# Delta-rule layer of a two-layer decoder: rounds in 64-row blocks, tile by tile, with the recurrence started after tile 0

## The chip, the cores and the metric

The kernel is one program on the 8 cores of one Trainium2 chip (two dies of four). Each core computes 128 of the 1024 output rows: it gets its sequence turned so that its own tile stands last, computes layer 0 and the delta rule over all 512 rows, and exchanges nothing with the others. The metric is the device time in microseconds of the slowest core, one launch.

## What is computed

Two decoder layers over a batch of 2 sequences of 512 rows of 128. Layer 0 is a small attention, a cross attention over 77 context rows and a mixture of experts; layer 1 is a delta-rule attention, a cross attention and another mixture of experts. The change touches the delta rule alone. In recurrent form it is, per head (4 heads, keys of 32, values of 64), for each row i of the sequence:

```
S = S + k_i beta_i (v_i - S^T k_i)^T        # state, 32 x 64
o_i = S^T q_i
```

with q and k made unit length (q also scaled by 32^-0.5) and beta a sigmoid; o is divided by its root mean square per head and projected back to 128. A core needs the state at the end of each chunk and the outputs of its last tile alone. For rows that lie behind its own tile in the true sequence `beta` is set to zero, so they leave the state as it is.

## The kernel before

Everything is written out by hand: five engine programs (`block.tensor`, `block.vector`, `block.scalar`, `block.gpsimd`, `block.sync`), each run in program order, tied by semaphores (`wait_ge`, `then_inc`). Nothing reorders them.

The 512 rows are HT = 4 tiles of 128, each tile CT = 4 chunks of CH = 32 rows, NC = 16 chunks in all. Rows lie on the partitions. Within a chunk the delta rule needs the inverse of a unit lower triangular 32x32 matrix per head. VectorE inverts the two 16-row halves of all 64 matrices (`inv_a`, `inv_x`), transposes the result back (L1228) and multiplies it by `d_pair` into `d_X` (L1230), the block-diagonal inverse. `d_L`, written by ScalarE out of the Gram matrices, holds the coupling of the lower half of a chunk to the upper one. Then TensorE solves in three rounds, each with 4 heads x 4 chunks = 16 matmuls for each tile, on the array's diagonal 32x32 blocks (`in_chunks`, L1649): first (`d_X` times the right-hand sides `d_r`), taken (`d_L` times that), solved (`d_X` times that, on top of first). After each round the tile is copied from PSUM (`ps`), tiles 0 and 1 by ScalarE (L727, L730), 2 and 3 by VectorE (L1238, L1241). The solution falls into `d_u` (64 values per head) and `d_w` (32 keys per head).

From `d_w` come the chunk transitions `d_m` (L1675, 64 matmuls of 32x32, evicted by L739 and L1248) and the transposed last tile `d_wT`. Then the recurrence: for n = 1 to 14, four matmuls of `d_m` with the state `d_S` (L1713, a step), VectorE adds the old state (L1257), and TensorE waits for `d_state` before the next step. The new contribution of a later chunk (`d_new`, L1684) is issued behind each step, for the last tile also `d_against_state` (L1695). `keep_warm` (L1352) issues matmuls on a constant, whose results nobody reads, to fill the rest of a slot: three of 256 columns up to the last tile, two after. Behind the last step come the outputs (L1730), their squares, a power on GpSimd (`root`, L430: GpSimd waits for `v_ready`, VectorE for `v_root`), the output projection (L1743) and the accumulation by VectorE (L1278), a norm, and a transposition (L1346) that begins the cross attention: its query is transposed at L1758, its scores are L1762.

Beside this the weights of layer 1's experts are prepared, one expert e after another: ScalarE makes a half-precision copy (`high_f`, L533) and a scaled one (`scale_f`, L540, which increments `f_scaled`), and for e = 4 to 8 GpSimd subtracts the two (L499). In GpSimd's program these five subtractions stand ahead of the root of the delta rule:

```
            for e in range(BY_DVE_F, NE):
                pool.wait_ge(s("f_scaled"), e - BY_DVE_F + 1)
...
            root(GH, rt[:, 0, 0:GH], rt[:, 2, 0:GH])
```

## Time and profile before

| | |
|---|---|
| median of 3 runs | 222.52 us (221.72 to 223.12) |
| profiled execution | 221.22 us, slowest core's span 219.4 us |
| spans of the eight cores | 209.8 to 219.4 us |
| TensorE / VectorE / ScalarE / GpSimd busy, slowest core | 92 / 61 / 59 / 30% |

### The profile page before, as it was taken

What the parts mean: (1) busy time and instruction counts of PE and PEld (TensorE: products, weight loads), DVE (VectorE), ACT (ScalarE), POOL (GpSimd) and SP (SyncE); (2) the same over time, 40 slices, a digit from 0 to 9 for tenths busy, and PEclk for the clock granted to TensorE, in tenths of its full rate; (3) what the DMA queues carried; (4) which work ended last, traced back from release to release, by engine and by line L of the source; (5) the groups of instructions that cost most, each with busy time, mean ns of one, the idle gap of its engine ahead of it and who ended that gap; (6) DMA issues with size and microseconds to landing.
All of it is one profiled execution on the core that took longest, in us unless ns stands there. A gap on an engine that the chain in (4) does not pass through costs nothing.

```text
span 219.4 us, 5809 instructions; the slowest of 8 cores (209.8 to 219.4 us)
## 1 busy us (share of the span) xinstructions
PE 201.2 (92%) x2422; PEld 139.3 (63%) x2422; DVE 132.9 (61%) x394; ACT 129.2 (59%) x277; POOL 66.7 (30%) x57
## 2 busy tenths in 40 slices
PE   7999999798699999999999998998899998979982
PEld 2438975676674577777779467496545553847881
DVE  2725977866737595979899879923111134145974
ACT  2036889987342999989999966831710031504460
POOL 7300004999920000000100105299650012001561
PEclk9999999999889999999999999999855579999999
DMA  4999996003292000203033000000000000000000
GB/s 123 230 355 344 236 336 196 7 0 108 73 267 93 0 3 0 86 26 100 12 110 108 1 3 4 0 7 3 6 0 3 3 0 0 3 0 0 3 4 13
DMA packets 7379, 15.73 MB, mean 72 GB/s; under 512 B 1955, under 2 KB 4235, under 8 KB 7256
## 3 DMA queue, kind: packets, MB, share of 16 engines
q1 hardware_dynamic: 7352, 15.35, 23.2%
q8 instruction: 19, 0.31, 0.6%
q14 instruction: 8, 0.07, 0.1%
HBM read 15.28 MB, written 0.07 MB: 70 GB/s over the span
## 4 chain that ended last, share of the span: by engine, by line
PE 67%; POOL 10%; DVE 10%; ACT 7%; issue 4%; POOLq 0%; DVEq 0%; ACTq 0%
PE ps L1352 14%; PE ps L1549 11%; PE ps L1536 11%; POOL arena L436 5%; PE ps L1649 4%; POOL cwf L448 3%; PE ps L1713 2%; PE ps L1346 2%; ACT arena L722 2%; PE ps L1419 2%; POOL arena L443 2%; ACT arena L604 2%; PE ps L1802 1%; PE ps L1684 1%; PE ps L1632 1%
## 5 line engine op out<-in xcount | busy, mean ns | idle before, releaser
L1352 PE MATMUL ps<-warm 128*128 128x512 f16 (+1 forms) x212 | 54.6, 402 | 1.2 <-DVE warm L993 1.2
L1352 PEld LDWEIGHTS ps<-warm 128*128 128x128 f16 x212 | 20.9, 106 | 22.6 <-issue 6.7
L430 POOL TENSOR_TENSOR rt<-rt,minus_half 128x1 f32<-128x1 f32 (+2 forms) x9 | 6.8, 753 | 80.5 <-DVE rt L1114 44.1
L1097 DVE SCALAR_TENSOR_TENSOR arena<-hid,arena 128x512 f16<-128x512 f32 x36 | 23.5, 688 | 6.1 <-ACT arena L658 6.0
L1549 PEld LDWEIGHTS ps<-cwf,arena 128*128 128x128 f16 x432 | 24.8, 98 | 1.9
L1549 PE MATMUL ps<-cwf,arena 128*128 128x128 f16 x432 | 25.4, 219 | 0.0
L653 ACT ACTIVATE hid<-ps,fb 128x512 f32<-128x512 f32 x36 | 24.0, 690 | 2.3 <-PE ps L1536 2.2
L1536 PE MATMUL ps<-arena,cwf 128*128 128x512 f16 x108 | 24.8, 379 | 0.0
L436 POOL TENSOR_TENSOR arena<-arena,sm 128x616 f32<-128x616 f32 x8 | 13.6, 1698 | 28.1 <-DVE sm L1060 28.0
L658 ACT ACTIVATE arena<-hid 128x512 f16<-128x512 f32 x36 | 21.8, 637 | 0.0
L1536 PEld LDWEIGHTS ps<-arena,cwf 128*128 128x128 f16 x108 | 10.3, 98 | 11.2
L604 ACT ACTIVATE arena<-ps,sm 128x77 f32<-128x77 f32 x64 | 14.9, 386 | 0.5 <-DVE sm L1055 0.5
L1491 PE MATMUL ps<-arena 128*128 128x128 f32 (+1 forms) x80 | 11.2, 293 | 2.9 <-DVE arena L1051 2.9
L1257 DVE TENSOR_TENSOR arena<-ps,arena 128x64 f32<-128x64 f32 x14 | 3.1, 224 | 16.3 <-PE ps L1713 16.3
L1491 PEld LDWEIGHTS ps<-arena 128*128 128x128 f32 (+1 forms) x80 | 10.4, 204 | 3.7 <-DVE arena L1051 3.4
L1086 DVE SCALAR_TENSOR_TENSOR pre<-ps,comb,pre 128x128 f32<-128x128 f32 x40 | 11.7, 342 | 1.2 <-PE ps L1549 0.8
L499 POOL TENSOR_TENSOR arena<-arena 128x1152 f16<-128x1152 f32 x5 | 11.7, 2365 | 1.7 <-ACT arena L540 1.7
L749 ACT ACTIVATE arena<-ps 128x128 f32<-128x128 f32 x2 | 0.6, 278 | 18.6 <-PE ps L1730 18.6
L1802 PE MATMUL ps<-hid,arena 128*128 128x128 f16 x162 | 10.5, 219 | 0.9 <-DVE hid L1320 0.9
L1447 PE MATMUL ps<-arena,xT 128*128 128x308 f32 x32 | 10.6, 421 | 0.0
L533 ACT ACTIVATE arena<-arena 128x1152 f16<-128x1152 f32 x9 | 10.4, 1156 | 0.0
L1802 PEld LDWEIGHTS ps<-hid,arena 128*128 128x128 f16 x162 | 9.4, 98 | 1.5 <-DVE hid L1320 1.2
(293 smaller groups left out, 365.0 us busy)
## 6 DMA issues: line engine op xcount, KB each, us to landing
arena<-in_fw SPq DMA_DIRECT2D x9, 576.0 KB, 4.5
...
```

What stands on the lines that cost most here:

```text
L436: nc.gpsimd.tensor_tensor(unit(u), unit(u), per_head(u, B_RS).unsqueeze(2).to_broadcast([P, UH, CTX]), ALU.mult).then_inc(s("b_prob"), 1)
L499: nc.gpsimd.tensor_tensor(fw[:, 1, e, :], f_stage[:, e % FSLOTS, :], fw[:, 0, e, :], ALU.subtract).then_inc(s("f_split_pool"), 1)
L604: ins = nc.scalar.activation(unit(u)[:, j, :], score_ps(u)[:, j // UC, j % UC, :], ACT.Exp, bias=per_head(u, B_MAX)[:, j:j + 1])
L653: nc.scalar.activation(hid[:, g % 2, c, :], ps[:, c, :], ACT.Gelu_apprx_tanh, bias=fb1[:, g, c:c + 1], scale=1.0 / (XS * WS)).then_inc(s(" ...
L658: nc.scalar.activation(hp[:, g % 2, 0, c - 1, :], hid[:, g % 2, c - 1, :], ACT.Copy, scale=HS).then_inc(s("c_high"), 1)
L1086: ins = nc.vector.scalar_tensor_tensor(pre[:, t, :], y, by, pre[:, t, :], ALU.mult, ALU.add)
L1097: nc.vector.scalar_tensor_tensor(hp[:, g % 2, 1, c, :], hid[:, g % 2, c, :], HS, hp[:, g % 2, 0, c, :], ALU.mult, ALU.subtract).then_inc(s ...
L1352: mm(ps[:, bank, at:at + w], warm[:, 0:128], warm[:, 0:w], start=start, stop=True, skip_group_check=not start)
L1491: ins = mm(ps[:, Y_BANK[t], 0:128], b_pT[0:w, k, :], b_vo[0:w, k, :], start=(k == 0), stop=(k == XK - 1))
L1536: ins = mm(ps[:, c, :], cw[:, p, g, 128 * c:128 * c + 128], xs[:, q, :], start=(i == 0), stop=(i == 2))
L1549: ins = mm(ps[:, 4 + g % 2, 128 * t:128 * t + 128], hp[:, g % 2, p, c, 128 * t:128 * t + 128], cw[:, q, g, F0 + D * c:F0 + D * c + D], sta ...
L1802: ins = mm(ps[:, 2 + 2 * (g % 2) + up, P * c:P * c + P], fw[:, p, g, o:o + P], f_xs[:, q, :], start=(i == 0 and c == 0), stop=(i == 2), sk ...
```

## The change

The rounds work on 64-row blocks: `d_X` and `d_L` get twice the columns, with zeros in the halves that couple different chunks (`d_four`, `low_par`, `parity`), and `in_pairs` issues 4 heads x 2 blocks = 8 matmuls for a tile. The rounds go tile by tile. VectorE scales `d_X` for one tile at a time and itself evicts tile 0 (`d_tile0`); ScalarE evicts tiles 1 to 3 and every chunk's transition, each in an instruction of its own. TensorE starts the recurrence after tile 0 is solved; tile 3's rounds, most of tile 2's, and the transitions of later chunks are issued in the slots behind the steps, in place of warm matmuls. `u` and `w` stay together in `d_uw`. The states' PSUM banks are three in place of four. On ScalarE `high_f` and `scale_f` of e = 7 and 8 stand at other places, `scale_f(8)` behind the Exp table.

The diff, cut to its core; removed lines that the listing above shows are partly left out.

```diff
-        SB = (4, 5, 6, 7)
-        AHEAD = 4
+        SB = (6, 7, 5)
+        AHEAD = 3
+        R2_BANK = (4, 5, 4, 4)
...
-            nc.gpsimd.memset(d_L[:, :, 0:HB], 0.0)
+            nc.gpsimd.memset(d_L, 0.0)
...
+            pair = sm[:, 192:224].rearrange("p (a m) -> p a m", a=2)
+            nc.gpsimd.tensor_tensor(d_four, pair.unsqueeze(1).to_broadcast([P, 2, 2, NM]),
+                                    parity[:, :].unsqueeze(2).unsqueeze(3).to_broadcast([P, 2, 2, NM]),
+                                    ALU.mult).then_inc(s("d_four"), 1)
+            pool.wait_ge(s("d_half"), HT)
             pool.wait_ge(s("d_pt"), 1)
             nc.gpsimd.tensor_tensor(d_P, d_P, tab("low_incl").unsqueeze(1).to_broadcast([P, GH, CH]),
...
-            nc.scalar.activation(d_L.rearrange("p (h t) i -> p h t i", h=GH)[:, :, :, HB:CH],
-                                 ps[:, 0:GH, :].rearrange("p h (t j) -> p h t j", t=HT)[:, :, :, HB:CH],
-                                 ACT.Copy, scale=tab("low16")[:, CH - 1:CH]).then_inc(s("d_lower"), 1)
+            act.wait_ge(s("d_zero"), 3)
+            act.wait_ge(s("d_pair"), 2)
+            for w in range(2):
+                nc.scalar.activation(d_L.rearrange("p (h t) i -> p h t i", h=GH)[:, :, :, CH * w + HB:CH * w + CH],
+                                     ps[:, 0:GH, :].rearrange("p h (t j) -> p h t j", t=HT)[:, :, :, HB:CH],
+                                     ACT.Copy, scale=low_par[:, w:w + 1]).then_inc(s("d_lower"), 1)
...
-            ins.then_inc(s("d_r"), 1)
-            for t in range(2):
+                ins.then_inc(s("d_r"), 1)
+            def first(t):
                 act.wait_ge(s("d_first_ps"), t + 1)
                 nc.scalar.activation(d_vb[:, t, :], ps[:, t, 0:GH * 96], ACT.Copy).then_inc(s("d_first_act"), 1)
-            for t in range(2):
+            def taken(t):
                 act.wait_ge(s("d_taken_ps"), t + 1)
-                nc.scalar.activation(d_g[:, t, :], ps[:, 4 + t, 0:GH * 96], ACT.Copy).then_inc(s("d_taken_act"), 1)
-            act.wait_ge(s("d_uw_ps"), 2)
...
+                nc.scalar.activation(d_g[:, t, :], ps[:, R2_BANK[t], 0:GH * 96], ACT.Copy).then_inc(s("d_taken_act"), 1)
+            def solved(t):
+                act.wait_ge(s("d_uw_ps"), t + 1)
+                nc.scalar.activation(d_uw[:, t].rearrange("p h w -> p (h w)"), ps[:, t, 0:GH * 96],
+                                     ACT.Copy).then_inc(s("d_uw"), 1)
+            def transition(n):
+                act.wait_ge(s("d_mt"), n)
+                nc.scalar.activation(d_m[:, n, :], ps[:, (n + 1) % 2, 384:384 + GK], ACT.Copy, scale=-1.0).then_inc(
+                    s("d_m"), 1)
+            first(1)
+            taken(1)
+            first(2)
+            solved(1)
+            transition(1)
+            transition(2)
+            taken(2)
+            transition(3)
+            transition(4)
+            first(3)
+            transition(5)
+            solved(2)
+            transition(6)
+            transition(7)
+            taken(3)
+            transition(8)
+            transition(9)
+            transition(10)
+            solved(3)
+            nc.scalar.activation(d_wo, ps[:, OT, 0:GH * 96].rearrange("p (h w) -> p h w", h=GH)[:, :, GV:96],
+                                 ACT.Copy).then_inc(s("d_uw"), 1)
+            transition(11)
             act.wait_ge(s("d_wT_ps"), 1)
...
-            for e in (7, 8):
-                high_f(e)
-                scale_f(e)
+            nc.scalar.activation(d_wT, ps[:, OT, 0:P], ACT.Copy).then_inc(s("d_wT"), 1)
+            transition(12)
+            high_f(7)
+            transition(13)
+            transition(14)
+            scale_f(7)
+            high_f(8)
...
             table(ACT.Exp)
+            scale_f(8)
...
-            link(nc.vector.tensor_scalar(half_of[:, 1:2], low, 1.0, None, ALU.add))
+            nc.vector.tensor_scalar(half_of[:, 1:2], low, 1.0, None, ALU.add)
+            link(nc.vector.tensor_reduce(parity[:, :], ident[:, :].rearrange("p (c q k) -> p q c k", q=2, k=CH),
+                                         AX.XY, ALU.add))
+            link(nc.vector.tensor_tensor(low_par[:, :], parity[:, :], low.to_broadcast([P, 2]), ALU.mult))
...
-            nc.vector.tensor_tensor(d_X.rearrange("p m (a j) -> p a m j", a=2), inv_back,
-                                    sm[:, 192:224].rearrange("p (a m) -> p a m", a=2).unsqueeze(3).to_broadcast(
-                                        [P, 2, NM, HB]), ALU.mult).then_inc(s("d_half"), 1)
+            dve.wait_ge(s("d_four"), 1)
+            def scaled(t):
+                for a in range(2):
+                    ins = nc.vector.tensor_tensor(
+                        d_X.rearrange("p (h t) (q a j) -> p t a h q j", t=HT, q=2, a=2)[:, t, a],
+                        inv_back.rearrange("p a (h t) j -> p t a h j", t=HT)[:, t, a].unsqueeze(2).to_broadcast(
+                            [P, GH, 2, HB]),
+                        d_four.rearrange("p q a (h t) -> p t a h q", t=HT)[:, t, a].unsqueeze(3).to_broadcast(
+                            [P, GH, 2, HB]), ALU.mult)
+                ins.then_inc(s("d_half"), 1)
+            scaled(0)
+            scaled(1)
+            scaled(2)
+            dve.wait_ge(s("d_first_ps"), 1)
+            nc.vector.tensor_copy(d_vb[:, 0, :], ps[:, 0, 0:GH * 96]).then_inc(s("d_tile0"), 1)
+            scaled(3)
             dve.wait_ge(s("d_sq"), 2)
...
+            dve.wait_ge(s("d_taken_ps"), 1)
+            nc.vector.tensor_copy(d_g[:, 0, :], ps[:, R2_BANK[0], 0:GH * 96]).then_inc(s("d_tile0"), 1)
+            dve.wait_ge(s("d_uw_ps"), 1)
+            nc.vector.tensor_copy(d_uw[:, 0].rearrange("p h w -> p (h w)"), ps[:, 0, 0:GH * 96]).then_inc(s("d_tile0"), 1)
...
-            pe.wait_ge(s("d_r"), 1)
             pe.wait_ge(s("d_pt"), 1)
-            pe.wait_ge(s("d_half"), 1)
-            pe.wait_ge(s("d_lower"), 1)
...
+            pe.wait_ge(s("d_lower"), 2)
+            def in_pairs(out, left, right, heads, start, stop):
+                for h in heads:
+                    for c in range(CT // 2):
+                        q = slice(2 * CH * c, 2 * CH * c + 2 * CH)
                         ins = mm(out[q, 96 * h:96 * h + 96], left(h)[q, :], right[q, 96 * h:96 * h + 96],
-                                 start=start(h), stop=stop, tile_position=(CH * c, CH * c), skip_group_check=True)
+                                 start=start(h), stop=stop, tile_position=(2 * CH * c, 2 * CH * c),
+                                 skip_group_check=True)
                 return ins
...
-            keep_warm(W[17], 7)
-            pe.wait_ge(s("d_uw"), 2)
-            nc.tensor.transpose(ps[:, 4, 0:128], d_w[:, OT, :], ident[:, :]).then_inc(s("d_wT_ps"), 1)
...
+            EACH, LOW, HIGH = range(GH), range(GH // 2), range(GH // 2, GH)
+            def first(t, heads=EACH):
+                pe.wait_ge(s("d_r"), t + 1)
+                pe.wait_ge(s("d_half"), t + 1)
+                ins = in_pairs(ps[:, t, :], lambda h: d_X[:, HT * h + t, :], d_r[:, t].rearrange("p h w -> p (h w)"),
+                               heads, lambda h: h == 0, False)
+                if heads[-1] == GH - 1:
+                    ins.then_inc(s("d_first_ps"), 1)
+            def evicted(t, stage):
+                if t == 0:
+                    pe.wait_ge(s("d_tile0"), ("d_first_act", "d_taken_act", "d_uw").index(stage) + 1)
+                else:
+                    pe.wait_ge(s(stage), t)
+            def taken(t, heads=EACH):
+                evicted(t, "d_first_act")
+                ins = in_pairs(ps[:, R2_BANK[t], :], lambda h: d_L[:, HT * h + t, :], d_vb[:, t, :],
+                               heads, lambda h: True, True)
+                if heads[-1] == GH - 1:
+                    ins.then_inc(s("d_taken_ps"), 1)
+            def solved(t, heads=EACH):
+                evicted(t, "d_taken_act")
+                ins = in_pairs(ps[:, t, :], lambda h: d_X[:, HT * h + t, :], d_g[:, t, :],
+                               heads, lambda h: False, True)
+                if heads[-1] == GH - 1:
+                    ins.then_inc(s("d_uw_ps"), 1)
...
+            def transition(n):
+                t, c = divmod(n, CT)
+                q = slice(CH * c, CH * c + CH)
+                for h in range(GH):
+                    ins = mm(ps[GK * h:GK * h + GK, (n + 1) % 2, 384:384 + GK], d_uw[q, t, h, GV:96],
+                             d_kq[q, t, h, :], start=True, stop=True, tile_position=(CH * c, GK * h))
+                ins.then_inc(s("d_mt"), 1)
...
+            def d_step(n):
+                pe.wait_ge(s("d_state"), n)
+                pe.wait_ge(s("d_m"), n)
                 o = GV * (n // len(SB))
-                pe.wait_ge(s("d_state"), n)
                 for h in range(GH):
                     k = slice(GK * h, GK * h + GK)
-                    ins = mm(ps[k, SB[n % len(SB)], o:o + GV], d_m[k, c, GK * t:GK * t + GK], d_S[k, n, :],
+                    ins = mm(ps[k, SB[n % len(SB)], o:o + GV], d_m[k, n, :], d_S[k, n, :],
                              start=False, stop=True, tile_position=(GK * h, GK * h), skip_group_check=True)
                 ins.then_inc(s("d_step"), 1)
-                if n + AHEAD - 1 < NC - 1:
-                    d_new(n + AHEAD - 1)
-                if n >= CT * OT:
+            first(0)
+            first(1)
+            first(2, LOW)
+            pe.wait_ge(s("d_zero"), 3)
+            pe.wait_ge(s("e_side"), len(VG) + 1)
+            taken(0)
+            taken(1)
+            first(2, HIGH)
+            solved(0)
+            solved(1)
+            taken(2, LOW)
+            evicted(0, "d_uw")
+            d_new(0).then_inc(s("d_step"), 1)
+            d_new(1)
+            transition(1)
+            d_new(2)
+            evicted(1, "d_uw")
+            transition(2)
+            taken(2, HIGH)
+            def rest_of_slot(n):
+                if n == 1:
+                    first(3, LOW)
+                elif n == 2:
+                    first(3, HIGH)
+                elif n == 3:
+                    solved(2)
+                elif n == 4:
+                    taken(3, LOW)
+                elif n == 5:
+                    taken(3, HIGH)
+                elif n == 6:
+                    keep_warm(W[18], 2, 2 * P)
+                elif n == 7:
+                    solved(3, LOW)
+                elif n == 8:
+                    solved(3, HIGH)
+                elif n == 10:
+                    pe.wait_ge(s("d_uw"), OT + 1)
+                    nc.tensor.transpose(ps[:, OT, 0:P], d_wo.rearrange("p h k -> p (h k)"), ident[:, :]).then_inc(
+                        s("d_wT_ps"), 1)
+                if n >= 9:
+                    keep_warm(W[9] if n < CT * OT else W[21], 4, 2 * P)
+            for n in range(1, NC - 1):
+                d_step(n)
+                if n + 2 < NC - 1:
+                    if (n + 2) % CT == 0:
+                        evicted((n + 2) // CT, "d_uw")
+                    d_new(n + 2)
+                    transition(n + 2)
+                elif n == CT * OT + 1:
+                    pe.wait_ge(s("d_m"), NC - 2)
+                    pe.wait_ge(s("d_wT"), 1)
+                    d_against_state(n - 1)
                     d_against_state(n)
-                keep_warm(W[9] if n < CT * OT else W[21], SB[(n + 2) % len(SB)], 2 * P, 2 * P, False)
+                else:
+                    d_against_state(n)
+                rest_of_slot(n)
             pe.wait_ge(s("d_state"), NC - 1)
             d_against_state(NC - 1)
-            keep_warm(W[20], SB[1])
+            keep_warm(W[20], 4)
```

ScalarE, from the copy of the transposed last tile `d_wT` (L736 before, L777 after) to the transposition's eviction ahead of the cross attention. L533 and L540 before are `high_f` and `scale_f`; before:

```order
L736 ACTIVATE wx<-ps 128x128 [waits d_wT_ps]
L739 ACTIVATE cwf<-ps 128x256 [waits d_mt]
L533 ACTIVATE arena<-arena 128x1152 [waits in_stage6]
L540 ACTIVATE arena<-arena 128x1152 [waits f_whigh]
L533 ACTIVATE arena<-arena 128x1152 [waits in_stage7]
L540 ACTIVATE arena<-arena 128x1152 [waits f_whigh]
L749 ACTIVATE arena<-ps 128x128 [waits d_o_ps]
L749 ACTIVATE arena<-ps 128x128 [waits d_on]
L752 ACTIVATE wx<-ps 128x256 [waits d_oT_ps]
L544 ACT_TABLE_LOAD
L544 ACTIVATE unused<-wscale 128x1
L521 ACTIVATE xT<-ps 128x128 [waits turned]
```

and after, where `high_f` is L540, `scale_f` is L547 and L751 evicts a transition:

```order
L777 ACTIVATE wx<-ps 128x128 [waits d_wT_ps]
L751 ACTIVATE cwf<-ps 128x32 [waits d_mt]
L540 ACTIVATE arena<-arena 128x1152 [waits in_stage6]
L751 ACTIVATE cwf<-ps 128x32 [waits d_mt] x2
L547 ACTIVATE arena<-arena 128x1152 [waits f_whigh]
L540 ACTIVATE arena<-arena 128x1152 [waits in_stage7]
L790 ACTIVATE arena<-ps 128x128 [waits d_o_ps]
L790 ACTIVATE arena<-ps 128x128 [waits d_on]
L793 ACTIVATE wx<-ps 128x256 [waits d_oT_ps]
L551 ACT_TABLE_LOAD
L551 ACTIVATE unused<-wscale 128x1
L547 ACTIVATE arena<-arena 128x1152 [waits f_whigh]
```

The second L547, `scale_f(8)`, has moved behind the outputs and the table load. GpSimd's order around the root is as before; in the new program, from the product on `d_P` on (L506 are the five subtractions, L433 the roots):

```order
L482 TENSOR_TENSOR arena<-arena,tabs 128x128 [waits d_pt,d_half]
L487 TENSOR_TENSOR wdo<-wdo,cols 128x256 [waits in_cols,in_later]
L493 TENSOR_TENSOR cwf<-e_k,tabs 128x1232 [waits e_side]
L501 TENSOR_TENSOR cwf<-cwf,tabs 128x432 [waits e_side] x3
L501 TENSOR_TENSOR cwf<-cwf,tabs 128x144 [waits e_side]
L506 TENSOR_TENSOR arena<-arena 128x1152 [waits f_scaled] x5
L433 TENSOR_TENSOR rt<-rt,minus_half 128x4 [waits v_ready]
```

The root stands behind all five, and the fifth waits for the `scale_f` that moved. TensorE at two steps of the recurrence, before (L1713 step, L1684 new contribution, L1352 warm):

```order
L1713 MATMUL ps<-arena,cwf 32x64 [waits d_state]
L1713 MATMUL ps<-arena,cwf 32x64 x3
L1684 MATMUL ps<-arena 32x64 x4
L1352 MATMUL ps<-warm 128x256 x3
L1713 MATMUL ps<-arena,cwf 32x64 [waits d_state]
```

and after, slots 2 and 3 (L1776 step, L1743 new contribution, L1753 transition, L1699 a round):

```order
L1776 MATMUL ps<-arena,cwf 32x64 [waits d_m,d_state]
L1776 MATMUL ps<-arena,cwf 32x64 x3
L1743 MATMUL ps<-arena 32x64 [waits d_uw]
L1743 MATMUL ps<-arena 32x64 x3
L1753 MATMUL ps<-arena 32x32 x4
L1699 MATMUL ps<-arena,cwf 64x96 [waits d_half,d_r]
L1699 MATMUL ps<-arena,cwf 64x96 x3
L1776 MATMUL ps<-arena,cwf 32x64 [waits d_m,d_state]
L1776 MATMUL ps<-arena,cwf 32x64 x3
L1743 MATMUL ps<-arena 32x64 x4
L1753 MATMUL ps<-arena 32x32 x4
L1699 MATMUL ps<-hid,cwf 64x96 [waits d_taken_act]
```

A step now also waits for its transition's eviction (`d_m`), and rounds stand where the warm matmuls stood.

## Rows read from the trace of the kernel before

**Rows 1.** Spans and mean granted clock of three of the eight cores.

```profile
core 0: 209.8 us, clock 0.988
core 1: 219.4 us, clock 0.944
core 2: 216.6 us, clock 0.959
```

**Rows 2.** Windows of core 1: length, busy times, then granted clock, DMA share, GB/s.

```profile
155.00:157.00 2.00, 1.04 (x14) 0.62 (x11) 0.33 (x2) 1.97 (x3) 0.77 (x1) 1.00 0.00 0
...
160.00:165.00 5.00, 5.00 (x76) 2.57 (x76) 0.90 (x4) 0.00 (x0) 2.18 (x1) 0.50 0.00 0
```

**Rows 3.** The additions of the recurrence, core 0 and then core 1.

```profile
L1257 DVE TENSOR_TENSOR arena<-ps,arena x14: 224/225/226, 156.4 to 166.5; 128x64 f32<-128x64 f32 x14
...
L1257 DVE TENSOR_TENSOR arena<-ps,arena x14: 223/224/226, 157.5 to 174.6; 128x64 f32<-128x64 f32 x14
```

**Rows 4.** Timeline of core 0, one step: start, length, engine, line, operation, idle before.

```profile
158.22 0.12 PEld L1713 LDWEIGHTS ps<-arena,cwf 32*32 32x32 f32 x4 [0.21 <-DVE arena L1257]
...
158.58 0.50 PE L1352 MATMUL ps<-warm 128*128 128x256 f16 x3
```

**Rows 5.** Timeline of core 1, from the inverse to the first steps.

```profile
138.37 3.92 ACT L722 ACTIVATE arena<-arena,rt 128x64 f32<-128x64 f32 x16
...
141.06 1.03 DVE L1230 TENSOR_TENSOR cwf<-wx,sm 128x512 f32<-128x512 f32 x1
...
142.35 2.84 PE L1649 MATMUL ps<-arena,cwf 32*32 32x96 f32 x128 [0.27 <-ACT arena L722]
...
143.27 0.49 ACT L727 ACTIVATE arena<-ps 128x384 f32<-128x384 f32 x1 [0.98 <-PE ps L1649]
...
144.66 1.15 DVE L1238 COPY arena<-ps 128x384 f32<-128x384 f32 x2 [2.17 <-PE ps L1649]
...
157.12 0.24 PE L1713 MATMUL ps<-arena,cwf 32*32 32x64 f32 x2 [1.08 <-issue]
```

**Rows 6.** Timeline of core 0, behind the last step.

```profile
169.76 0.38 ACT L752 ACTIVATE wx<-ps 128x256 f32<-128x256 f32 x1 [0.53 <-PE ps L1736]
169.97 1.01 POOL L430 TENSOR_TENSOR rt<-rt,minus_half 128x4 f32<-128x4 f32 x1 [8.79 <-DVE rt L1274]
170.17 1.28 ACT L544 ACT_TABLE_LOAD   x1
...
170.31 0.71 PE L1743 MATMUL ps<-wdo,wx 64*128 64x128 f32 x8
...
171.14 1.51 DVE L1278 SCALAR_TENSOR_TENSOR pre<-ps,rt,pre 128x128 f32<-128x128 f32 x4 [1.25 <-PE ps L1743]
...
171.28 2.75 PE L1352 MATMUL ps<-warm 128*128 128x512 f16 x12
...
174.46 0.33 PE L1346 MATMUL ps<-ident,res 128*128 128x128 f32 x1 [0.43 <-DVE res L863]
```

**Rows 7.** Timeline of core 1, a `scale_f` and the last two subtractions.

```profile
156.24 1.16 ACT L540 ACTIVATE arena<-arena 128x1152 f32<-128x1152 f32 x1
...
157.48 4.70 POOL L499 TENSOR_TENSOR arena<-arena 128x1152 f16<-128x1152 f32 x2 [1.71 <-ACT arena L540]
```

**Rows 8.** Timeline of core 1, from the accumulation to the cross attention's scores.

```profile
180.76 1.51 DVE L1278 SCALAR_TENSOR_TENSOR pre<-ps,rt,pre 128x128 f32<-128x128 f32 x4 [1.25 <-PE ps L1743]
...
185.09 1.89 PE L1352 MATMUL ps<-warm 128*128 128x512 f16 x8
...
187.70 2.47 PE L1762 MATMUL ps<-cwf 128*128 128x128 f32 x20 [0.46 <-ACT cwf L761]
```

**Rows 9.** Windows of core 1, TensorE alone: length, busy, granted clock, DMA share, GB/s.

```profile
56.00:58.00 2.00, 0.19 (x1) 1.00 0.00 0
58.00:60.00 2.00, 2.00 (x12) 0.59 0.59 161
```

**Rows 10.** Timeline of core 1, a VectorE product of 256 elements and the idle before it.

```profile
129.25 0.42 DVE L1150 TENSOR_TENSOR arena<-arena 128x256 f32<-128x256 f32 x1 [1.02 <-ACT arena L684]
```

More of the change, by code:

```diff
@@ L155, in program @@
         plus_half = sb("plus_half", [P, 1])
+        parity = sb("parity", [P, 2])
+        low_par = sb("low_par", [P, 2])
         warm = sb("warm", [P, 512], F16)
@@ L226, in program @@
         cut = Carve(cwf, 0, NE * 2 * F0)
-        d_m, d_X = cut(CT, HT * GK), cut(NM, CH)
+        d_m, d_X = cut(NC, GK), cut(NM, 2 * CH)
         e_kT, e_vb, e_pT = cut(EK * P), cut(EK, 144), cut(EK, P)
@@ L1638, in _ @@
             keep_warm(W[8], 6)
[L1639 removed]
             pe.wait_ge(s("d_pt"), 1)
[L1641 to L1648 removed]
+            pe.wait_ge(s("d_lower"), 2)
+            def in_pairs(out, left, right, heads, start, stop):
+                for h in heads:
+                    for c in range(CT // 2):
+                        q = slice(2 * CH * c, 2 * CH * c + 2 * CH)
```

70 lines of the change are left out of this document (9 added, 61 removed).

## The prediction

> **What bounds the kernel now.** I read first the spans of the cores: core 1 needs 219.4 us at a mean granted clock of 0.944, core 2, the shortest of six such, 216.6, and core 0 209.8 at 0.988, with core 6 like it [rows 1]. So six cores lose 7 to 10 us, and the time is theirs. The windows say where: on core 1 the granted clock is 1.00 in 155 to 157 and 0.50 in 160 to 165 [rows 2]. That stretch is the recurrence. Its step is TensorE (four matmuls of 32x32), then one VectorE addition (L1257), and back. The 14 additions run from 156.4 to 166.5 on core 0, 0.78 us each, and from 157.5 to 174.6 on core 1, 1.31 us each [rows 3]: the same program at TensorE's two levels, 2.4 and 1.2 GHz. In a step at the full clock TensorE's queue idles 0.21 us for VectorE although three warm matmuls are queued in it [rows 4]: the loop is a latency, and other work of about the size of the three warm matmuls fits in without lengthening it.
>
> Ahead of it stands a serial block. On core 1 the rounds start at 142.34, when ScalarE has scaled the last tile (L722) and VectorE has written `d_X` (L1230, 141.06 to 142.09); 3 x 64 matmuls run until 151.93; then come the evictions, a transposition, 64 tiny matmuls for the transitions, their evictions (to 155.2), and a gap of 1.1 us that nothing in the profile explains [rows 5]. Step 1's addition comes at 157.5 [rows 3]. From the end of the inverse (141.02, just ahead of L1230) to that addition are 16.5 us, and only tile 0 and chunk 1 of all this are needed for it.
>
> **The new start.** All on core 1's axis. VectorE scales `d_X` tile by tile, two products of 128 elements each. L1230 wrote 512 in 1.03 us, a quarter is 0.26; a contiguous product of 256 takes 0.42 [rows 10], of 128 therefore some 0.25; short strides and eight starts add, so I take 0.36 each, 0.72 a tile (bounds 0.5 and 0.8). Tile 0 is ready at 141.8 and its `d_r` long before (ScalarE needs a quarter of 3.92 us per tile, from 138.4). The 19 warm matmuls ahead of the rounds end then too, so first(0) starts at 141.9.
>
> A tile round was 16 matmuls, 32 recorded instructions: 2.84/128 = 22 ns each, 0.71 us. Now it is 8 matmuls, 16 instructions, on 64-row blocks. Lower bound, if only instructions cost: 0.35. Upper, if two 64-row blocks did not run beside each other: 128x128 fp32 instructions take 2.47/20 = 0.123 us for 128 columns [rows 8], hence 0.093 for 96, 1.5 us a round. The nearest row is the output projection, whose matmuls also alternate between the two 64-row halves: 8 instructions in 0.71 us, of which some 0.25 is the last one's latency, so 0.045 for 96 columns and 0.7 a round [rows 6]. I take 0.65, and 0.25 more until a reader sees the result. An eviction of a whole tile is 0.575 on VectorE, 0.49 on ScalarE [rows 5].
>
> The chain: first(0) 141.9 to 142.8 (seen); VectorE is in scaled(1) and (2) until 143.25, evicts until 143.85; taken(0) 143.95 to 144.8; VectorE still has scaled(3) and the two small `q_sq` operations until 145.1, evicts until 145.7; solved(0) 145.8 to 146.7; evicted 147.3; d_new(0) and the state copy until 148.05; step 1 behind taken(2)'s upper half at 148.4. Tiles 1 and half of 2 fill TensorE in between, ScalarE evicting them. Step 1's addition then starts at 148.85, against 157.5: 8.65 us earlier.
>
> **The steps.** At the full clock a slot lasts 0.78 us and holds step, next-new, transition (8 recorded instructions each) and half a tile round (0.32 us), in place of three warm matmuls (0.32 us [rows 4]). Costs above that: slot 3 has a whole tile round and slot 6 six warm matmuls, +0.17 each; slot 13 waits for the last transition, +0.2. ScalarE now evicts in every slot a transition (0.2 us, an estimate from 0.38 for 256 columns [rows 6]) and often a tile (0.49), under 0.78, so it keeps up; only high_f(7), 1.16 us [rows 7], stands ahead of transition(13), +0.2. More small instructions could bring gaps like the unexplained 1.1 us: 0 to 2 us, I take 0.3. The last addition is at 148.85 + 13 x 0.78 + 1.04 = 160.0, against 174.6: **-14.6 us** on core 1, and with a start 0.2 earlier -6.7 on core 0. This supposes the full clock. For it speaks that core 0, at a mean of 0.988, holds it through steps with the same 0.32 us of wide work, and that the weak stretch on core 1 just before its fall, the 64 tiny matmuls and the gap, 52% busy in 155 to 157 [rows 2], is gone.
>
> From the last addition to the head projections' first VectorE accumulation (L1278) pass 180.8 - 174.6 = 6.2 us on core 1 and 171.1 - 166.5 = 4.6 on core 0 at the full clock [rows 3, 6, 8]: **-1.5 us**, rounded down.
>
> **Where it is given back.** ScalarE's scale_f(8) is moved from the steps to behind `d_oT` and the Exp table. It costs ScalarE nothing that anyone waits for, but GpSimd's queue is in program order: the fifth `f_split` subtraction (L499, 2.36 us) needs it, and behind that subtraction stands GpSimd's root(GH), which L1278 needs. Today the subtractions end at 162.2 on core 1 and the root starts 0.09 us after VectorE asks (169.97 to 170.98 on core 0) [rows 6, 7]. After, on core 0's axis as it is now: `d_oT` ends 170.14, table load 1.28 and its activation to 171.7, scale_f(8) 1.16 to 172.9, subtraction to 175.3, root 1.01 to 176.3, L1278 at 176.4 instead of 171.14: **+5.3 us**, on every core. Nothing else covers it, as the whole tail hangs on L1278.
>
> It has a second price. TensorE's queue then holds `d_y`, a bias matmul and 12 warm matmuls, which end at 174.0, and next the transposition at 174.46 [rows 6]; that comes 5.3 us later, so TensorE idles for 5.6 us. The trace shows what less does: on core 1 TensorE was busy 0.19 us of 56 to 58, and the granted clock was 0.59 in 58 to 60 [rows 9], full again within 4 us. So I expect 1.2 GHz at the restart: the 8 warm matmuls ahead of `e_q` take 1.7 us more (1.89 now), the 20 instructions of the scores up to 2.4 more (2.47 now) [rows 8], less what the clock's return saves. Bounds 0 and 5, I take **+2.6 us**.
>
> Small edits at nothing: `parity` and `low_par` (0.3 + 0.2 us on VectorE) lie in VectorE's 1.02 us wait before L1150 [rows 10]; the second `d_lower` copy stands under the 19 warm matmuls and the inverse; `d_four` and the larger memset are on GpSimd well before their use. Without that cover each would cost its own duration, 0.2 to 0.5 us.
>
> Sum on core 1: 219.4 - 14.6 - 1.5 + 5.3 + 2.6 = 211.2 us of span. The profiled execution took 221.22, 1.8 above its span, and the median of the runs is 1.3 above that: 213.0 by the first, 214.3 with both. **Forecast 213.5 us**, 4% faster. Core 0 alone: 209.8 - 6.7 + 5.3 + 2.6 = 211.0, so the cores end together. Differences within 1% can't be told from none here.
>
> **Rivals.** (a) The clock still falls in the steps on one core, since VectorE's and ScalarE's turns leave TensorE gaps at 143 to 148 and the slots are no denser than before. Slots then take 1.31 for 0.78, 14 x 0.53 = +7.4 us, and where a whole round or six warm matmuls make TensorE the bound, about +1 more: 213.5 + 8.5 = 222 if it falls at step 1, 218 if halfway. Chance 0.16. (b) 64-row and 32-row matmuls do not share the array as I took it. Rows: the present steps already go 32-row, 128-row, 32-row in 0.78 us. If the rounds cost 1.5 instead of 0.65, the eight rounds of tiles 0 to 2 before step 1 lose up to 6 and the slots' four rounds 2: 213.5 + 6 + 2 = 221.5; chance 0.05. The Trainium skill, "TensorEngine Tiling (Array Packing)", section Key Properties, says that changing the tiling mode drains the TensorE; by it every slot pays the same two changes as today, and the result is (b) only if the drain of a 64-row mode is longer. (c) The root does not wait, because I misread GpSimd's order, or the tail keeps its clock: 208 to 211, chance 0.12; the order of the new program, with the five subtractions ahead of the root, speaks against the first half. (d) Slower: the clock falls before 145, in the waits between tile 0's rounds. Then the rounds, now TensorE's bound, double (8 x 0.65 = +5), and (a) comes on top: 213.5 + 5 + 8.5 = 227. It decides from a fall before step 1; against it, the same place follows 19 warm matmuls. Chance 0.07.
>
> **Chances.** The forecast's own case (211 to 216.5) holds 0.60. Faster by over 1% is under 220.3: 0.60 + 0.12, half of (a): 0.80. Within 1%: 0.12. Slower: 0.08, mostly (d). The range 209 to 221 leaves out part of (a), (d) and the lower end of (c).
>
> **What would show it.** Right: the 14 additions start near 149 and end near 160 on all cores, 0.78 apart; the root's idle ends with the fifth subtraction, L1278 starts about 10 us after the last addition; TensorE idles over 5 us before the transposition, with the granted clock near 0.5 after. Wrong: additions over 1 us apart, tile rounds over 1 us, or VectorE waiting for ScalarE's transitions (`d_m`) in the slots, which would make ScalarE the bound of the steps. The weakest numbers are the clock in the steps and the 2.6 us of the tail.

## The result, and the profile after

The changed kernel takes 213.22 us in the median of four runs (212.62 to 215.57), the kernel before, beside it on the same chip, 222.56 us (221.72 to 223.12): a ratio of 0.960, 95% interval 0.950 to 0.970. The forecast was 213.5 us.

The spans of the cores, first, have come together. These are three of the eight, with the mean granted clock; before, core 1 had 219.4 us at 0.944 [rows 1]:

```profile
core 0: 211.2 us, clock 0.982
...
core 1: 210.5 us, clock 0.982
...
core 7: 211.8 us, clock 0.974
```

The windows of core 7, the slowest now (length, busy times of TensorE, weight loads, VectorE, ScalarE and GpSimd, then granted clock, DMA share, GB/s), show the recurrence at the full clock where core 1 had 0.50 [rows 2], and the low clock in a new place, behind 3 us without one matmul:

```profile
155.00:157.00 2.00, 2.00 (x70) 1.46 (x66) 0.47 (x3) 1.04 (x5) 2.00 (x2) 1.00 0.00 0
160.00:165.00 5.00, 5.00 (x115) 2.54 (x115) 2.03 (x7) 2.77 (x6) 2.37 (x1) 1.00 0.01 3
170.00:173.00 3.00, 0.00 (x0) 0.00 (x0) 1.98 (x7) 0.00 (x0) 0.77 (x1) 1.00 0.00 0
173.00:175.00 2.00, 0.52 (x2) 0.23 (x2) 0.39 (x2) 0.28 (x1) 0.56 (x1) 0.67 0.00 0
175.00:178.00 3.00, 3.00 (x8) 1.39 (x9) 0.90 (x4) 0.37 (x2) 0.55 (x1) 0.50 0.00 0
178.00:180.00 2.00, 1.54 (x5) 0.57 (x4) 0.00 (x0) 0.28 (x1) 0.00 (x0) 0.50 0.00 0
```

The additions (now L1309), on core 0 and then core 7, answer [rows 3]. They start 8 us earlier than on either core of before, but 13 intervals take 12.5 and 12.4 us, where core 0 needed 10.1 before. These are the longest of the eight cores, whose 13 intervals take 12.0 to 12.5:

```profile
L1309 DVE TENSOR_TENSOR arena<-ps,arena x14: 224/225/226, 148.2 to 160.7; 128x64 f32<-128x64 f32 x14
...
L1309 DVE TENSOR_TENSOR arena<-ps,arena x14: 223/225/226, 148.7 to 161.1; 128x64 f32<-128x64 f32 x14
```

The timeline of core 7 from the scaling to step 1, against [rows 5]. 40 recorded matmuls of 64 rows (two for each fp32 matmul) start within 1.7 us, 0.69 us for the 16 of one tile, and the three evictions of tile 0 are L1292, L1298 and L1300:

```profile
141.03 1.80 DVE L1280 TENSOR_TENSOR cwf<-wx,sm 128x128 f32<-128x128 f32 x6
...
142.16 1.87 PE L1699 MATMUL ps<-arena,cwf 64*64 64x96 f32 x40
...
143.09 0.56 DVE L1292 COPY arena<-ps 128x384 f32<-128x384 f32 x1 [0.25 <-PE ps L1699]
...
144.81 0.56 DVE L1298 COPY hid<-ps 128x384 f32<-128x384 f32 x1
...
146.39 0.56 DVE L1300 COPY arena<-ps 128x384 f32<-128x384 f32 x1 [1.02 <-PE ps L1699]
```

Two slots of core 7 (a slot is the time from one step to the next), TensorE alone: step (L1776), next-new (L1743), transition (L1753), half a round (L1699). From step to step 0.88 us pass: the small ones start within 0.40, and from the first matmul of the half round to the next step are 0.48. In the slot after, which has twice as many, these are 151.25 - 150.44 = 0.81. So 8 of them cost 0.33, and by these two slots 0.15 is left over whatever their number:

```profile
149.16 0.26 PE L1776 MATMUL ps<-arena,cwf 32*32 32x64 f32 x4
...
149.36 0.27 PE L1753 MATMUL ps<-arena 32*32 32x32 f32 x5
149.56 0.55 PE L1699 MATMUL ps<-arena,cwf 64*64 64x96 f32 x8
150.04 0.26 PE L1776 MATMUL ps<-arena,cwf 32*32 32x64 f32 x4
...
150.44 0.88 PE L1699 MATMUL ps<-hid,cwf 64*64 64x96 f32 x16
151.25 0.26 PE L1776 MATMUL ps<-arena,cwf 32*32 32x64 f32 x4
```

And the timeline of core 7 behind the last step, against [rows 6, 8]. Read it as a chain: table load, scaling (L547), fifth subtraction (L506), root (L433), accumulation (L1330), transposition (L1398), then 8 warm matmuls at half speed, 3.62 us for 1.89:

```profile
164.81 1.28 ACT L551 ACT_TABLE_LOAD   x1
...
165.92 2.75 PE L1404 MATMUL ps<-warm 128*128 128x512 f16 x12
...
166.22 1.15 ACT L547 ACTIVATE arena<-arena 128x1152 f32<-128x1152 f32 x1
167.44 2.36 POOL L506 TENSOR_TENSOR arena<-arena 128x1152 f16<-128x1152 f32 x1 [4.40 <-ACT arena L547]
169.76 1.01 POOL L433 TENSOR_TENSOR rt<-rt,minus_half 128x4 f32<-128x4 f32 x1
170.81 1.51 DVE L1330 SCALAR_TENSOR_TENSOR pre<-ps,rt,pre 128x128 f32<-128x128 f32 x4 [6.27 <-POOL rt L433]
...
174.12 0.48 PE L1398 MATMUL ps<-ident,res 128*128 128x128 f32 x1 [5.44 <-DVE res L905]
...
175.54 3.62 PE L1404 MATMUL ps<-warm 128*128 128x512 f16 x8
...
185.41 0.26 DVE L1343 RECIPROCAL rt<-ps 128x16 f32<-128x16 f32 x1 [7.65 <-PE ps L1894]
```

### The profile page after: what moved, and what is told of

Same layout as the page of the kernel before. It is cut to its first block, busy times and chain, and to the rows that moved or that the text cites. A ratio compares the mean times of both kernels' runs of the same rounds, so it can differ in the third digit from the quotient of the medians.

```text
span 211.8 us, 5380 instructions; the slowest of 8 cores (210.4 to 211.8 us)
## 1 busy us (share of the span) xinstructions
PE 190.9 (90%) x2185; PEld 135.5 (64%) x2185; DVE 133.2 (63%) x399; ACT 132.8 (63%) x295; POOL 66.9 (32%) x58
## 4 chain that ended last, share of the span: by engine, by line
PE 66%; POOL 12%; DVE 10%; ACT 6%; issue 3%; POOLq 0%; ACTq 0%; DVEq 0%
PE ps L1404 12%; PE ps L1601 11%; PE ps L1588 11%; POOL arena L439 5%; PE ps L1699 4%; POOL cwf L451 3%; PE ps L1398 2%; PE ps L1471 2%; POOL arena L446 2%; ACT arena L611 2%; PE ps L1921 2%; PE ps L1776 1%; PE ps L1684 1%; PE ps L1881 1%; POOL rt L433 1%
## 5 line engine op out<-in xcount | busy, mean ns | idle before, releaser
L1404 PE MATMUL ps<-warm 128*128 128x512 f16 (+1 forms) x183 | 45.9, 395 | 1.2 <-DVE warm L1035 1.2
L1404 PEld LDWEIGHTS ps<-warm 128*128 128x128 f16 x183 | 18.4, 105 | 19.9 <-issue 5.1
L433 POOL TENSOR_TENSOR rt<-rt,minus_half 128x1 f32<-128x1 f32 (+2 forms) x9 | 6.8, 753 | 66.2 <-DVE rt L1156 44.2
L1588 PEld LDWEIGHTS ps<-arena,cwf 128*128 128x128 f16 x108 | 10.3, 98 | 11.2
L506 POOL TENSOR_TENSOR arena<-arena 128x1152 f16<-128x1152 f32 x5 | 11.8, 2369 | 6.9 <-ACT arena L547 6.9
L540 ACT ACTIVATE arena<-arena 128x1152 f16<-128x1152 f32 x9 | 10.4, 1157 | 0.0
L514 POOL TENSOR_TENSOR hid<-hid 128x384 f16<-128x384 f32 x8 | 7.2, 916 | 8.8 <-ACT hid L821 8.8
L1097 DVE TENSOR_REDUCE sm<-ps 128x8 f32<-128x616 f32 x8 | 6.4, 795 | 5.4 <-PE ps L1499 5.4
## 6 DMA issues: line engine op xcount, KB each, us to landing
wx<-in_wxq SPq DMA_DIRECT2D x1, 512.0 KB, 11.2
```

The source lines that it names most:

```text
L506: nc.gpsimd.tensor_tensor(fw[:, 1, e, :], f_stage[:, e % FSLOTS, :], fw[:, 0, e, :], ALU.subtract).then_inc(s("f_split_pool"), 1)
L1404: mm(ps[:, bank, at:at + w], warm[:, 0:128], warm[:, 0:w], start=start, stop=True, skip_group_check=not start)
L1588: ins = mm(ps[:, c, :], cw[:, p, g, 128 * c:128 * c + 128], xs[:, q, :], start=(i == 0), stop=(i == 2))
```

## Experiments on the tail

These four ran on one chip, with the kernel before at 221.82 us. A median span below is that of the eight cores; the changed kernel's is 210.9.

**The scaling alone moved back**, on ScalarE:

```diff
             high_f(8)
+            scale_f(8)
 
             act.wait_ge(s("d_o_ps"), 1)
...
             table(ACT.Exp)
-            scale_f(8)
```

> The changed kernel with one line moved back: ScalarE's scale_f(8) directly behind high_f(8), ahead of its wait for the outputs' matmuls, as in the kernel before. Theory (the give-back of 5 us is GpSimd's queue, fed by this scaling): ScalarE scales at 161.6 to 162.8, inside its wait until 163.3; GpSimd subtracts 163.0 to 165.4 and the root follows at 165.4 to 166.4, so the head projections' first accumulation starts at about 166.45 instead of 170.81, 4.4 us earlier. TensorE's idle stretch ahead of the transposition shrinks from 5.4 to 1.1 us, the clock stays, and a further 2.4 us goes: 213.2 - 4.4 - 2.4 = 206.5 us, and about 209 if the clock falls there anyway. Rival (the table load on ScalarE, or the normalisation's own chain, holds the root, not the subtraction): within 1 us of 213.

Measured: 207.73 us, ratio 0.939 (0.932 to 0.945), median span 204.8, 6.1 less. The clock is 1.00 in the tail. On core 7 GpSimd runs the last two subtractions without a pause, and the root starts at 165.2 instead of 169.8 us:

```profile
160.43 4.70 POOL L506 TENSOR_TENSOR arena<-arena 128x1152 f16<-128x1152 f32 x2 [2.36 <-ACT arena L547]
165.23 1.01 POOL L433 TENSOR_TENSOR rt<-rt,minus_half 128x4 f32<-128x4 f32 x1
```

**The root alone moved ahead**, on GpSimd (`f_low_part` is the subtraction, put into a helper):

```diff
-            for e in range(BY_DVE_F, NE):
+            for e in range(BY_DVE_F, NE - 1):
                 f_low_part(e)
             root(GH, rt[:, 0, 0:GH], rt[:, 2, 0:GH])
-            for _ in range(4):
+            for n in range(4):
                 root(1, V_ONE, Y_ONE)
+                if n == 1:
+                    f_low_part(NE - 1)
```

> The changed kernel, with GpSimd's queue alone changed: its root of the four head norms and two of the four single roots stand ahead of the fifth subtraction; ScalarE's scale_f(8) stays behind the table load. Theory (only the order in GpSimd's queue delays the root): the root starts when VectorE asks, at 164.6, the accumulation at 165.7 instead of 170.81, so 5.1 us earlier, and the clock in the tail holds, 2.4 us more: 213.2 - 5.1 - 2.4 = 205.7 us, some 0.8 under the run that moves the scaling. Rival (ScalarE's later scaling delays its next evictions, or something behind the root, so that the root's start alone buys little): 209 to 213 us.

Measured: 207.67 us, ratio 0.935 (0.930 to 0.939), median span 203.8, 7.1 less. ScalarE still scales late. On core 7 the accumulation (L1334 here) waits for the projection's matmuls again, as before the change [rows 6], and the subtraction runs where nobody waits for it:

```profile
164.34 1.01 POOL L433 TENSOR_TENSOR rt<-rt,minus_half 128x4 f32<-128x4 f32 x1 [1.57 <-DVE rt L1330]
...
171.20 2.36 POOL L505 TENSOR_TENSOR arena<-arena 128x1152 f16<-128x1152 f32 x1
```

```profile
165.52 1.51 DVE L1334 SCALAR_TENSOR_TENSOR pre<-ps,rt,pre 128x128 f32<-128x128 f32 x4 [1.25 <-PE ps L1866]
```

So the wait is GpSimd's queue, and nothing that ScalarE does late costs time by itself. The clock is 1.00 in the tail here too.

**The wait kept, TensorE busy in it.** `W[11]` is 36 instead of 12.

> The changed kernel with 36 instead of 12 warm matmuls ahead of the transposition in the tail, at 0.229 us each: TensorE is busy until 174.2 instead of 168.7, and the wait for the root stays. Theory (the second price of the wait, 2.4 us by the stretch from the accumulation to the reciprocal, 14.60 us after against 12.20 before, is the fallen clock): the granted clock stays 1.00, 213.2 - 2.4 = 210.8 us. Rival (the 2.4 us are late evictions or a late root of ScalarE and GpSimd, not the clock): 213.2 within 0.5 us, with the clock at 1.00.

Measured: 212.18 us, ratio 0.959 (0.952 to 0.966), median span 208.7, 2.2 less. On core 7 the wait for the root is as long as it was, 6.28 us, but the 8 warm matmuls take 1.89 us again. The ratio alone, with an interval of 0.7%, doesn't show 2 us; the spans and the rows do:

```profile
164.65 7.93 PE L1404 MATMUL ps<-warm 128*128 128x512 f16 x36
172.85 0.33 PE L1398 MATMUL ps<-ident,res 128*128 128x128 f32 x1 [0.26 <-DVE res L905]
...
173.87 1.89 PE L1404 MATMUL ps<-warm 128*128 128x512 f16 x8
```

**The same line moved in the kernel before**, and nothing else: `scale_f(8)` behind `table(ACT.Exp)`.

> The kernel before, with ScalarE's scale_f(8) alone moved to behind the Exp table load, where the changed kernel has it. Theory (this one line costs the wait and the clock together, whatever stands ahead): on every core the accumulation comes 5.1 us later and the tail takes 2.4 us more, 222.6 + 7.5 = 230.1 us. Rival 1 (on the cores where the clock is already low in the steps, the idle stretch falls into the low clock and costs nothing further): 222.6 + 5.1 = 227.7 us. Rival 2 (the price belongs to the new rounds on ScalarE and not to this line): 222.6 within 1 us.

Measured: 229.09 us, 7.3 above the kernel before. The profile has both kinds of core. Cores 1, 5, 6 and 7, whose clock held in the steps, need 217.3 to 218.9 us against 209.8 for core 0 of before [rows 1]; cores 0, 2, 3 and 4, whose clock fell there, 224.4 to 227.1 against 216.6 to 219.4. The first rival falls: by the tail their clock is back, and falls once more. One line costs some 8 us on either kind of core here (7.3 by the medians of the runs), and 6 to 7 us of span in the changed kernel.

## Experiments on the clock and the slots

The kernel before, beside these, took 221.26 us, and 221.51 us beside the two halves of the filling.

**The weak place of the kernel before filled.**

```diff
-W = (28, 2, 4, 14, 8, 22, 4, 1, 19, 3, 3, 12, 8, 3, 17, 3, 0, 5, 6, 0, 3, 2, 4, 4, 3)
+W = (28, 2, 4, 14, 8, 22, 4, 1, 19, 3, 3, 12, 8, 3, 17, 3, 0, 5, 14, 0, 3, 2, 4, 4, 3)
...
                                  d_kq[q, t, h, :], start=True, stop=True, tile_position=(CH * c, GK * h))
+                if c < CT - 1:
+                    keep_warm(1, 7)
             ins.then_inc(s("d_mt"), 1)
```

> The kernel before, its order of work kept, with TensorE's weak place ahead of the steps filled: one warm matmul of 512 columns after each of the first three groups of transitions (0.23 us each, on the path), and 14 instead of 6 warm matmuls ahead of step 1 (0.86 us more, inside the 1.1 us gap). Theory (about half of the gain is the clock that no longer falls in the steps; the fall is triggered at this place): the granted clock stays 1.00 through the steps on all cores, 14 additions take 10.1 us on each, 221.9 - 7.5 + 0.7 = 215 us, and 2 to 3 us of the change's gain remain for its order of work. Rival (the steps themselves are too thin for the clock, wherever the fall starts; then the change's denser slots are what holds it): the clock falls a few us later, 219 to 223 us.

Measured: 213.96 us, ratio 0.966 (0.959 to 0.972), spans 210.4 to 211.8, clock 0.992 to 1.000 on all cores. So the old order with eleven more warm matmuls is as fast as the change. On core 7:

```profile
L1257 DVE TENSOR_TENSOR arena<-ps,arena x14: 224/225/226, 157.2 to 167.4; 128x64 f32<-128x64 f32 x14
```

**Either half of that filling.** First `W[18]` = 14 alone, then the three between the groups alone:

> The kernel before with one number changed: 14 instead of 6 warm matmuls of 256 columns ahead of step 1 (half of the filling of the run that held the clock at 214.0 us). Theory 1 (the gap of 0.9 to 1.1 us ahead of step 1 is what brings the clock down, and warm matmuls in it are free): the clock stays 1.00 through the steps, 213.5 us. Theory 2 (the gap comes after so many instructions, whatever they are, because TensorE's instructions are loaded in pieces; the eight warm matmuls stand on the far side of it or only push step 1 back): a gap of about 1 us with no releaser stays in the trace, the clock falls on most cores, 221 to 222.5 us.

> The kernel before with the other half of the filling: one warm matmul of 512 columns after each of the first three groups of transitions, and the 6 ahead of step 1 left as they were. Theory 1 (the gap alone decides): it stays, and the clock falls on most cores, 221.3 + 0.7 = 222 us. Theory 2 (the 64 tiny matmuls run faster than their instructions are loaded, and 0.7 us of wide work between them gives the loading its time): the gap shrinks by about 0.7 us, step 1 is not later than before, and where the clock holds on all cores the time is 213.0 to 213.5 us.

Measured: 213.95 us, ratio 0.964 (0.957 to 0.971), and 213.91 us, ratio 0.964 (0.959 to 0.968). In both the clock holds through the steps on all cores. With `W[18]` = 14 the gap has not gone: it is 0.75 to 1.18 us on the eight cores, against 0.94 to 1.63 before. In the kernel before it stands behind 6 warm matmuls and 5 of step 1 [rows 5]; now, on core 7, behind 11 warm ones:

```profile
154.60 1.38 PE L1352 MATMUL ps<-warm 128*128 128x256 f16 x11
157.16 0.49 PE L1352 MATMUL ps<-warm 128*128 128x256 f16 x3 [1.18 <-issue]
157.57 0.26 PE L1713 MATMUL ps<-arena,cwf 32*32 32x64 f32 x4
```

It comes after the same number of instructions, not at the same work. So the second theory of that expectation had the gap right and the clock wrong: five more warm matmuls on the near side of the gap and three on the far one are enough. With the three between the groups no gap is seen on cores 0, 3, 6 and 7 (on cores 0 and 7 the last additions start at 167.8 and 167.0 us); 0.18 us is left on core 1, 0.46 on core 4 and 0.73 on cores 2 and 5. This is core 5:

```profile
160.50 0.25 PE L1715 MATMUL ps<-arena,cwf 32*32 32x64 f32 x3 [0.73 <-issue]
```

So the second theory of the second expectation has the gap right on half of the cores. The clock holds with and without it, and before the change core 7 lost its clock behind a gap of 0.94 us, as long as those on cores 0 and 6, which kept theirs. That more work at this place holds the clock is shown twice; that the gap alone brings it down is not.

**The slots' rounds as 32-row matmuls.** In the slots alone, shown against the lines that they stand in for:

```diff
-                    for c in range(CT // 2):
-                        q = slice(2 * CH * c, 2 * CH * c + 2 * CH)
-                        ins = mm(out[q, 96 * h:96 * h + 96], left(h)[q, :], right[q, 96 * h:96 * h + 96],
+                    for c in range(CT):
+                        q, j = slice(CH * c, CH * c + CH), CH * (c % 2)
+                        ins = mm(out[q, 96 * h:96 * h + 96], left(h)[q, j:j + CH], right[q, 96 * h:96 * h + 96],
...
-                                 start=start(h), stop=stop, tile_position=(2 * CH * c, 2 * CH * c),
+                                 start=start(h), stop=stop, tile_position=(CH * c, CH * c),
```

> The changed kernel, with the rounds inside the slots (all of tile 3, the solve of tile 2) as 16 matmuls of 32 rows in place of 8 of 64. What it leaves out: the products of the off-diagonal 32x32 block in these rounds. The slots then hold matmuls of one tile shape, but 8 more recorded instructions per half round. In the changed kernel a slot with a half round takes 0.88 us: 24 small instructions in 0.40, 8 of 64 rows in 0.33 (as much as 8 more of them add in slot 3), and 0.15 between the last of these and the next step. Theory 1 (the 0.15 us is a price of going from 64-row to 32-row matmuls): these slots fall to about 0.78, the last addition comes 0.8 us earlier relative to the first, 212.4 us. Theory 2 (the slots are bound by the number of instructions): 8 more at 22 ns are 0.18 for each half round, the slots go to 0.95 and more, the last addition comes 0.4 to 1 us later, 213.5 to 214.2.

Measured: 214.80 us, ratio 0.970 (0.966 to 0.975). Both theories have one half. The slots with half a round fall from 0.88 or 0.90 to 0.73 us, with 8 more instructions in each: the 0.15 us goes with the 64-row matmuls, and I read it as the price of changing between them and 32-row ones. The run takes away the 64-row matmuls and the changes together, so it doesn't tell this price from a latency of the last 64-row matmul. But three intervals grow to 2.47, 1.68 and 1.60 us on core 7. In the first of them TensorE waits for nothing that is seen:

```profile
149.12 0.82 PE L1713 MATMUL ps<-hid,cwf 32*32 32x96 f32 x25
151.16 0.35 PE L1713 MATMUL ps<-hid,cwf 32*32 32x96 f32 x3 [1.21 <-issue]
```

Two more, of 0.87 and 0.36 us, follow at 155.18 and 158.81, with 126 recorded matmuls between one and the next. The changed kernel shows no such gap on any core between 143 and 165 us. But some of its runs of matmuls are stretched, and no other engine is named for it. In slots 4 and 13, on core 0 and then core 5:

```profile
151.16 0.82 PE L1699 MATMUL ps<-arena,hid 64*64 64x96 f32 x8
...
159.28 0.74 PE L1763 MATMUL ps<-arena,wx 32*32 32x64 f32 x32
...
150.94 0.55 PE L1699 MATMUL ps<-arena,hid 64*64 64x96 f32 x8
...
158.78 0.61 PE L1763 MATMUL ps<-arena,wx 32*32 32x64 f32 x32
```

The intervals between additions that hold them are 1.16 and 1.11 us on core 0, and 0.88 and 0.99 on core 5. With this and 0.53 us for the second row on the shortest cores, stretches of up to 0.3 us are what sets the cores' 12.0 to 12.5 us apart.

**The rounds of the slots ahead of the steps**, warm matmuls in the slots as before the change.

> The changed kernel with the five half and whole rounds of the slots (first, taken and solved of tile 3, solved of tile 2) put ahead of step 1, and three warm matmuls of 256 columns in each slot as before the change. Theory (filling the slots is worth what the rounds would cost ahead of them, less the surplus that they cost in them): step 1 comes 3.6 us later (four rounds of 0.7, and 0.8 of waits for evictions that nothing fills); the slots fall to 0.78 us, so the 13 intervals to 10.4 from 12.4; net +1.6 us, 214.8 us. Rival 1 (the slots' surplus is the transitions and their evictions, not the 64-row rounds): the slots stay at 0.88 or more, net +3, 216.2. Rival 2 (the longer solid stretch costs nothing since evictions hide): net below 0, under 213.

Measured: 215.40 us, ratio 0.973 (0.968 to 0.978). The first addition is at 151.3 us on core 7, 2.6 later than in the changed kernel (3.1 on core 0); the 13 intervals take 11.0 us:

```profile
L1303 DVE TENSOR_TENSOR arena<-ps,arena x14: 224/225/225, 151.3 to 162.4; 128x64 f32<-128x64 f32 x14
```

An interval is 0.84 us here, where I expected 0.78. The eight instructions of the transition and the change to wide warm matmuls and back make TensorE the bound even without a round: the one interval with all of these but two warm matmuls for three is 0.73. The first theory has the time to within 0.6 us, the first rival is right that a slot without rounds is longer than before. Filling the slots with rounds is worth 1.6 us of span (a median of 212.5 against 210.9).

**The best of it put together**: the root ahead, `W[18]` = 3, `high_f(7)` behind `transition(14)`.

> The version that the results point to: the changed kernel with GpSimd's root ahead of its fifth subtraction (7 us by the spans of that run), the six warm matmuls of slot 6 cut to three (slot 6 from 1.16 to about 0.85 us, -0.3), and ScalarE's high_f(7) moved behind transition(14) (slot 12 from 1.12 to about 0.9, -0.2). Expected: 207.3 - 0.5 = 206.8 us, last addition 0.5 us earlier than in that run. Rival (the fourth subtraction, now 1.2 us later, holds the root): 207.5 to 208 us, with the root waiting for GpSimd again. Second rival (three fewer warm matmuls let the clock fall in the steps): above 211.

Measured: 205.79 us, ratio 0.929 (0.926 to 0.932), spans 202.4 to 204.0. Slot 6 takes 0.83 us for 1.16. The last interval stays at 1.02 to 1.15 us on cores 0, 5 and 7, so `high_f(7)` was not what lengthened it; in other runs it is 0.91 with `high_f(7)` in its place. It goes with the stretch of the 32 matmuls of `d_against_state` in that slot: 1.14 to 1.15 us on the four cores where these take 0.76 us, 1.02 on the three with 0.64, 0.91 on core 2 with 0.53. No engine is named for the stretch.

## Why the prediction held, and where it did not

**The time is right, one term was mis-sized, and the largest joins two causes.** By its own steps:

- New start: step 1's addition was expected at 148.85 us, and comes at 148.0 on core 1, whose axis the forecast used, 148.2 on core 0 and 148.7 on core 7. A tile round takes 0.69 us for 0.65, `scaled` 0.37 a product for 0.36.
- Steps, the term that missed: 0.78 us a slot and 1.04 of extras, 11.2 in all, were expected; 12.0 to 12.5 are measured (12.1 on core 1, 12.4 on core 7). I took the slot to stay a latency, with 0.32 us of rounds in place of as much warm work. But the rounds come with the transitions' eight instructions and the 0.15 us that goes with the 64-row matmuls, and together that is 0.88. Slots 3 and 6 take 1.21 and 1.16 us where 0.95 was expected. The 0.2 us for `high_f(7)` had the wrong cause, as the last run shows; the 0.3 for gaps came as stretches of up to 0.5 in all. Where TensorE's work without this price was less (the 32-row run), the slot was 0.73. The Trainium skill, "TensorEngine Tiling (Array Packing)", section Key Properties, says that a change of tiling mode drains TensorE; the 0.15 us fits that. I used it only in rival (b), with the argument that before the change each slot pays two such changes as well. It does, but there the loop waited for VectorE 0.21 us in each step [rows 4], which had room for them. ScalarE was not the bound, as forecast: no VectorE wait in the slots names it.
- Clock in the steps: it holds on all eight cores, as supposed. But the term of -14.6 us on core 1 joins two things. 13 intervals at 1.31 against 0.78 us are 7.0, and the -1.5 behind them is the clock's too: 8.5 us on core 1, and eight warm matmuls take 7.6 off the kernel's time (213.95 us). The forecast had the two apart only in its -6.7 for core 0. What the order of work is worth is 6 to 7 us: the last addition is at 167.2 to 167.5 in the three filled kernels (medians of the cores) and 160.3 after, and the runs without the give-back take 207.7 us against 213.95.
- The give-back: last addition to accumulation was expected as 4.6 + 5.3 = 9.9 us, and is 9.7 on cores 0, 1 and 7. Its cause is shown twice, from ScalarE's side and from GpSimd's.
- The tail's clock: +2.6 expected. From the accumulation to the reciprocal are 14.60 us on core 7; in the run that kept TensorE busy 12.19 (169.54 to 181.73): +2.4. Of this 1.7 is in the 8 warm matmuls, as expected, and 0.3 in the scores, for which up to 2.4 was allowed.
- From the profiled execution to the median: 213.0 was forecast for the profiled one, and 0.5 of a possible 1.3 added for the median. The profiled one took 213.62, with 211.8 us of span for 211.2, and the median is 0.4 lower. So 0.9 us of luck covers the 0.6 by which the parts came out too long; on core 7 the steps are 1.2 over, and the start and the tail take back 0.5.

Where the gain went: the order of work gives 6 to 7 us, one line of it takes back 6 to 7, and what remains of the 4% is about what the clock gives by itself: the filled kernels' ratio of 0.964 is not told apart from 0.960.

**To carry to other kernels.** When a change both reorders work and moves the granted clock, run the old order with its weak place filled: here eight warm matmuls did as much as the whole change. List the program order of every queue that a moved instruction feeds, GpSimd's above all; a late 2.4 us operation ahead of a 1 us root cost 6 to 7 us, as much as the new order saved. In a loop that is a latency, new work is free only up to the idle time that the row shows, and a change of tile shape counts as work.

**What was not expected of the hardware.** The place of TensorE's pauses goes by a count of instructions, not by the work. The gap ahead of step 1, which the prediction left unexplained, is 0.94 to 1.63 us on the eight cores of before. On every one of them it stands exactly 256 recorded matmuls behind a first gap of 0.56 to 0.89 us, and it moves with that count when warm matmuls are put in. On core 0 of before the two are:

```profile
149.19 1.85 PE L1649 MATMUL ps<-hid,cwf 32*32 32x96 f32 x79 [0.56 <-issue]
...
155.97 0.24 PE L1713 MATMUL ps<-arena,cwf 32*32 32x64 f32 x2 [0.94 <-issue]
```

The DMA view of core 7 of before shows a queue for instructions at work there (packets, MB and share of 16 engines, from 145 to 165 us):

```profile
q8 instruction: 5, 0.08, 1.6%
```

Here runs of 32-row matmuls at 8 to 22 ns an instruction have gaps of up to 1.63 us. Mixed with wide or 64-row ones the pause is shorter (0 to 0.73 us, and stretches of up to 0.3 in the changed kernel), but it is not gone: on core 0 of the changed kernel the two stretched runs are 242 to 282 recorded matmuls apart, so 256 fits them as well. That the loading of instructions is the cause fits these rows, but no run changed the loading itself, and why the gap stays long with eight warm matmuls ahead of step 1 and shrinks with three between the groups is open. Fewer, larger matmuls can so be worth more than their own time: the 32-row slots saved 0.15 us each and lost 2.4 us to three gaps on core 7.
